# Attention and feed-forward over 32 batches: the loops on the engines written out

## The chip, the core and the metric

The kernel runs on one core of a Trainium2 chip. The metric is the device time of one execution in microseconds (us). The kernel before took 1850.11 us, the median of three runs between 1850.02 and 1850.15.

The core has engines with a program of their own each: TensorE (PE, matrix products; PEld is its loading of weights), VectorE (DVE), ScalarE (ACT), GpSimd (POOL) and SyncE (SP), which here issues all the DMAs. They meet at semaphores.

## The reference

For each of 32 batches, x and a context of 512 rows by 512 columns:

```python
xn  = layernorm(x)
q   = xn @ Wq.T + bq;  k = ctx @ Wk.T + bk;  v = ctx @ Wv.T + bv
x1  = x + softmax(q @ k.T) @ v
W2  = W + up_aux @ (lora_up @ (lora_down @ down_aux))
out = x1 + layernorm(x1) @ W2.T + b
```

## The kernel before

All products are made in a split form: each operand is kept as a high part and a remainder (names ending in _hi and _lo), and a product is three matmuls, hi by hi, hi by lo and lo by hi (lines L891 to L893, function `product`). The weights of q and k are multiplied into one matrix m ahead of the batches, and the low-rank update is added to W.

A batch is then five products of 512 by 512 by 512, each in four tiles j of 128 rows, each tile 12 matmuls of 128 by 128 by 512: g (the normalized x by m, into bank_gv), the scores (ctx by g, into bank_s), v (ctx by Wv, into bank_gv), the feed-forward product of the batch before (x1T by wf, into bank_af) and the output (pT by v, into bank_af). That makes 240 matmuls a batch. PE's order in a step is g, v(0), scores, v(1) to v(3), feed-forward of the batch before, output.

Three operands have to be turned: the normalized x, the probabilities p and the normalized x1. DVE transposes blocks of 32 by 32 in place (L651, tiles xn_blocks and rows_blocks), and SP moves the blocks to their places with DMAs (`move_blocks`, L251): 16 moves of 64 KB for each operand, 48 in a batch, into x1T_lo, xnT_lo and pT_lo, in this order. ACT makes the high part of what has landed (L403 for p, L412, L416) and DVE or POOL the remainder (L624 on DVE for p). SP also loads the next x (L234) and context (L241) and stores the result (L305).

At the end of a step DVE makes x1 from the output product (L724), its statistics (L727 to L733) and the first two transpositions of x1; it begins the next step with the third (`turn_x1(b - 1, 2)`), then the remainder of g's first tile (`lo_of_g`, L742), which empties the bank that PE needs for g's third tile. The last of DVE's operations that the first output tile waits for is the sum of the feed-forward result (`y_of`, L675, tile x_sb), which stands behind the four remainders of p.

Each engine's program is written by a function `step(third, slot, first, last)` for one batch; the buffers of x rotate through three slots. The function `every_batch(engine, step)` calls it: batch 0 apart, then a loop on the engine (`engine.Fori`, L223) of ten iterations with three batches each (1 and 2 of one third, 0 of the next), then batch 31 apart. Within the loop `t` is a register, so that the batch number, what a wait waits for and the place of a DMA in x, ctx and out are worked out by register instructions. Each of the five engines has its own loop.

Of the kernel before, what the change touches and what calls it, by code (L numbers as in the profile page):

```python
# [17 lines left out]
def xattn_ffn_kernel(nc, x, ctxT, wq, wk, wkT, wvT, wT, bq, bk_column, bk, bv, b_ffn,  # L18
                     lora_downT, lora_upT, down_aux, up_auxT, out):
    B, S, D = x.shape  # L20
# [9 lines left out]
    with ExitStack() as stack:  # L30
# [178 lines left out]
        def count(b, j):  # L209
            return b * NT + (j + 1)  # L210

        def tile(j):
            return slice(j * P, (j + 1) * P)

        def full(t):
            return t.bitcast(F32)
# [1 line left out]
        def spread(bank_):  # L218
            return bank_[:, :].rearrange("p (c q) -> p c q", c=NT)

        def every_batch(engine, step):
            step(0, 0, first=True)
            with engine.Fori(0, B // 3) as t:  # L223
                step(t, 1)
                step(t, 2)
                step(t + 1, 0)
            step(B // 3, 1, last=True)

        block = stack.enter_context(nc.Block())
# [1 line left out]
        @block.sync  # L231
        def _(sp):
            def load_x(b, slot, j):
                sp.dma_start(x_sb[:, slot, j, :], x[b, tile(j), :]).then_inc(x_in[j], DMA)  # L234

            def load_wqk(c):
                sp.dma_start(wq_raw[:, c, :], wq[tile(c), :]).then_inc(wqk_in[c], DMA)
                sp.dma_start(wk_raw[:, c, :], wk[tile(c), :]).then_inc(wqk_in[c], DMA)

            def load_ctx(b):  # L240
                sp.dma_start(ctx_raw[:, :, :], ctxT[b].rearrange("(c p) s -> p c s", p=P)  # L241
                             ).then_inc(ctx_in, DMA)

            def move_blocks(blocks, whole, landed):


                for a in range(NQ):
                    for d in range(NQ):
                        to = full(whole[d * Q:(d + 1) * Q, :, :]).rearrange(
                            "p c (j a r) -> p (c j) a r", j=NT, a=NQ)[:, :, a, :]  # L250
                        sp.dma_start(to, blocks[a * Q:(a + 1) * Q, d, :, :, :].rearrange("p c j r -> p (c j) r")  # L251
                                     ).then_inc(landed, DMA)

            load_x(0, 0, 0)
            load_x(0, 0, 1)
            load_wqk(0)
            load_x(0, 0, 2)
            load_x(0, 0, 3)
            for c in range(1, NT):
                load_wqk(c)  # L260
            sp.dma_start(bk_col[:, :], bk_column).then_inc(bk_col_in, DMA)
            sp.dma_start(ldT_sb[:, :], lora_downT).then_inc(lora_in, DMA)
            sp.dma_start(luT_sb[:, :], lora_upT).then_inc(lora_in, DMA)
            sp.dma_start(down_sb, down_aux).then_inc(lora_in, DMA)
            sp.dma_start(up_sb, up_auxT).then_inc(lora_in, DMA)
            sp.dma_start(bq_rows, bq).then_inc(wkT_in, DMA)
            sp.dma_start(bk_rows, bk).then_inc(wkT_in, DMA)
            sp.dma_start(wkT_raw, wkT.rearrange("(c p) e -> p c e", p=P)).then_inc(wkT_in, DMA)
            load_ctx(0)
            for e in range(NT):  # L270
                sp.wait_ge(wqk_lo_set[e], 2)
            sp.dma_start(wvT_raw, wvT.rearrange("(c p) e -> p c e", p=P)).then_inc(wv_in, DMA)
            sp.wait_ge(u_done, 1)
            sp.dma_start(wfT_raw, wT.rearrange("(c p) e -> p c e", p=P)).then_inc(wf_in, DMA)
            sp.wait_ge(g_bias_set, NT + 1)
            sp.dma_start(bv_rows[:, :], bv).then_inc(bias_in, DMA)
            sp.dma_start(b_rows[:, :], b_ffn).then_inc(bias_in, DMA)

            def step(third, slot, first=False, last=False):
                b = third * 3 + slot  # L280
                if not last:
                    if first:
                        sp.wait_ge(wf_lo_set, NT)
                    else:

                        sp.wait_ge(y_out, (b - 1) * NT * DMA + DMA)
                        sp.wait_ge(wv_lo_set, NT)
                    for j in range(NT):
                        load_x(b + 1, (slot + 1) % 3, j)
                    sp.wait_ge(ctx_lo_set, count(b, NT - 1))  # L290
                    load_ctx(b + 1)
                if not first:
                    sp.wait_ge(x1_turned, count(b - 1, NT - 1))
                    move_blocks(rows_blocks, x1T_lo, x1T_in)
                if not last:
                    sp.wait_ge(g_done, count(b, NT - 1))
                    sp.wait_ge(xn_turned, count(b, NT - 1))
                    move_blocks(xn_blocks, xnT_lo, xnT_in)
                if not first:
                    sp.wait_ge(p_turned, count(b - 1, NT - 1))  # L300
                    move_blocks(rows_blocks, pT_lo, pT_in)
                if not first:
                    for j in range(NT):
                        sp.wait_ge(y_set, count(b - 1, j))
                        sp.dma_start(out[b - 1, tile(j), :], x_sb[:, (slot + 2) % 3, j, :]).then_inc(y_out, DMA)  # L305

            every_batch(sp, step)
            for j in range(NT):
                sp.wait_ge(y_set, count(B - 1, j))
                sp.dma_start(out[B - 1, tile(j), :], x_sb[:, (B - 1) % 3, j, :]).then_inc(y_out, DMA)  # L310
            sp.wait_ge(y_out, DMA * (1 + B * NT))

        @block.scalar
        def _(act):
# [62 lines left out]
            def step(third, slot, first=False, last=False):  # L377
# [102 lines left out]
                norm_of_x1(b, slot, 0, last)  # L480
                norm_of_x1(b, slot, 1, last)

            every_batch(act, step)

            def last_hi_of_x1(j):
                act.wait_ge(last_x1T_done, j + 1)
# [10 lines left out]
        def _(pool):  # L497
# [76 lines left out]
            def step(third, slot, first=False, last=False):  # L574
# [35 lines left out]
                for j in range(NT):  # L610
                    rstd_of_x1(b, j)

            every_batch(pool, step)
            for j in range(NT):
                add_b(B - 1, (B - 1) % 3, j)

        @block.vector
        def _(dve):
# [250 lines left out]
                    turn_x1(b, 1)  # L869
                x1_and_its_stats(b, slot, 3)  # L870

            every_batch(dve, step)

            def last_lo_of_x1(j):
                dve.wait_ge(x1T_hi_set, count(B - 1, j))
# [9 lines left out]
        def _(pe):  # L885
# [150 lines left out]
                for j in range(NT):  # L1036
                    output(j)

            every_batch(pe, step)

            def last_x1T(j):
                pe.wait_ge(xn1_set, count(B - 1, j))
# [64 lines left out]
```

## Time and profile before

| | |
|---|---|
| median of three runs | 1850.11 us |
| profiled execution | 1853.33 us, its span 1851.5 us |
| PE busy | 1804.5 us, 97% of the span, 7820 matmuls |
| DVE busy | 1188.7 us, 64% |
| POOL, ACT busy | 965.7 us (52%), 745.3 us (40%) |
| DMA | 205.53 MB, mean 111 GB/s |

The time of the profiled execution includes what lies around its span, 1.83 us. The span runs from the first to the last instruction. Busy PE is time in which a matmul is under way; register, branch, semaphore and DMA-issuing instructions are not counted as busy. A releaser is what ended an engine's wait as far as the semaphores show; "issue" is time in which the engine waited for nothing that the profile shows. DMA queues carry the data (queue 1) and packets of kind "instruction".

### The profile page before, as it was taken

To read this page: it belongs to the slowest core of one execution; us is meant where nothing else is said; L and a number is where in the kernel's file an instruction comes from. 1 tells how busy PE (TensorE), PEld (TensorE's weight loads), DVE (VectorE), ACT (ScalarE), POOL (GpSimd) and SP (SyncE) were. 2 spreads that over 40 slices of the span, in tenths; PEclk is the share of its full clock that TensorE was granted. 3 is DMA by queue.
4 is the path that set the end of the run, shared out by engine and by line. 5 is a ranking of instruction groups with operands and counts; after the bars stand their busy time and mean duration, and the time that the engine had idled before them with its cause. 6 is when DMAs were issued, how large, how long until landed. Compare 5 with 4: busy or idle time off the path is not lost.

```text
span 1851.5 us, 26182 instructions
## 1 busy us (share of the span) xinstructions
PE 1804.5 (97%) x7820; PEld 1466.9 (79%) x7820; DVE 1188.7 (64%) x2713; ACT 745.3 (40%) x1313; POOL 965.7 (52%) x1094
## 2 busy tenths in 40 slices
PE   7989999999999999999999999999999999999998
PEld 5667887887888788788878887887888788788887
DVE  4756666666666666666666666666666666666654
ACT  4333344433344433344433444433344433344431
POOL 2355555555556455556555555555556455556551
PEclk8989999999999999999999999999999999999999
DMA  5144454554454444454545454554454444454522
GB/s 188 56 104 119 117 129 81 117 121 114 118 127 93 108 121 118 115 128 89 114 117 118 119 129 83 115 120 114 119 129 92 106 120 118 114 124 94 114 51 67
DMA packets 843236, 205.53 MB, mean 111 GB/s; under 512 B 790795, under 2 KB 790795, under 8 KB 843169
## 3 DMA queue, kind: packets, MB, share of 16 engines
q1 hardware_dynamic: 843168, 204.90, 47.3%
q14 instruction: 58, 0.47, 0.1%
q8 instruction: 10, 0.16, 0.0%
HBM read 73.71 MB, written 33.55 MB: 58 GB/s over the span
## 4 chain that ended last, share of the span: by engine, by line
PE 86%; DVE 5%; SPq 4%; issue 3%; DMA 1%; ACT 1%; POOL 1%; DVEq 0%; POOLq 0%; ACTq 0%
PE bank_af L891 12%; PE bank_af L893 11%; PE bank_af L892 11%; PE bank_gv L891 11%; PE bank_gv L893 10%; PE bank_gv L892 10%; PE bank_s L893 6%; PE bank_s L892 6%; PE bank_s L891 6%; SPq L251 4%; DVE rows_blocks L651 1%; DVE stats L632 1%; DVE gT_lo L742 1%; DVE pT_lo L624 1%; DVE x_sb L724 1%
## 5 line engine op out<-in xcount | busy, mean ns | idle before, releaser
L374 ACT ACTIVATE row<-x_sb,offset,rstd 128x512 f32<-128x512 f32 x128 | 104.1, 814 | 368.0 <-POOL offset L551 368.0
L547 POOL TENSOR_TENSOR rstd<-var_eps,minus_half 128x1 f32<-128x1 f32 x128 | 70.2, 549 | 307.0 <-DVE var_eps L731 307.0
L891 PE MATMUL bank_gv<-xnT_hi,m_hi 128*128 128x512 f32 x512 | 206.0, 402 | 23.6 <-DVE gT_lo L742 18.2
L532 POOL TENSOR_TENSOR ctx_lo<-ctx_raw,ctx_hi 128x512 fp32r<-128x512 f32 x128 | 163.7, 1301 | 101.0 <-DVE pT_lo L624 79.3
L891 PE MATMUL bank_af<-v_hi,pT_hi 128*128 128x512 f32 x512 | 201.2, 393 | 6.3 <-DVE v_lo L624 4.1
L891 PE MATMUL bank_gv<-wv_hi,ctx_hi 128*128 128x512 f32 x512 | 202.2, 395 | 2.5
L651 DVE STREAM_TRANSPOSE rows_blocks<-row 128x512 f32<-128x512 f32 x248 | 174.8, 705 | 45.1 <-ACT row L374 38.0
L542 POOL TENSOR_TENSOR x1T_lo<-x1T_lo,x1T_hi 128x512 fp32r<-128x512 f32 x124 | 157.7, 1294 | 87.3 <-ACT x1T_hi L412 87.1
L892 PE MATMUL bank_gv<-xnT_lo,m_hi 128*128 128x512 f32 x512 | 202.2, 395 | 0.0
L893 PE MATMUL bank_gv<-xnT_hi,m_lo 128*128 128x512 f32 x512 | 202.2, 395 | 0.0
L891 PE MATMUL bank_af<-wf_hi,x1T_hi 128*128 128x512 f32 x512 | 200.0, 391 | 1.9 <-DVE x1T_lo L624 1.9
L892 PE MATMUL bank_af<-v_lo,pT_hi 128*128 128x512 f32 x512 | 200.3, 391 | 0.0
L893 PE MATMUL bank_af<-v_hi,pT_lo 128*128 128x512 f32 x512 | 200.2, 391 | 0.0
L892 PE MATMUL bank_af<-wf_lo,x1T_hi 128*128 128x512 f32 x512 | 199.9, 390 | 0.0
L893 PE MATMUL bank_af<-wf_hi,x1T_lo 128*128 128x512 f32 x512 | 199.9, 390 | 0.0
L893 PE MATMUL bank_gv<-wv_hi,ctx_lo 128*128 128x512 f32 x512 | 199.6, 390 | 0.0
L892 PE MATMUL bank_gv<-wv_lo,ctx_hi 128*128 128x512 f32 x512 | 199.3, 389 | 0.0
L891 PE MATMUL bank_s<-ctx_hi,gT_hi 128*128 128x512 f32 x512 | 199.3, 389 | 0.0
L893 PE MATMUL bank_s<-ctx_hi,gT_lo 128*128 128x512 f32 x512 | 199.2, 389 | 0.0
L892 PE MATMUL bank_s<-ctx_lo,gT_hi 128*128 128x512 f32 x512 | 199.2, 389 | 0.0
L383 ACT ACTIVATE gT_hi<-bank_gv,g_bias 128x512 fp32r<-128x512 f32 x128 | 88.2, 689 | 242.8 <-PE bank_gv L893 242.8
L752 DVE TENSOR_REDUCE minus_top<-bank_s 128x1 f32<-128x512 f32 x128 | 88.4, 691 | 140.2 <-PE bank_s L893 140.2
(118 smaller groups left out, 3687.8 us busy)
## 6 DMA issues: line engine op xcount, KB each, us to landing
x_sb<-in_x SPq DMA_DIRECT2D x128, 256.0 KB, 3.3
ctx_raw<-in_ctxT SPq DMA_DIRECT2D x32, 1024.0 KB, 7.1
out<-x_sb SPq DMA_DIRECT2D x128, 256.0 KB, 2.0
xnT_lo<-xn_blocks SPq DMA_DIRECT2D x496, 64.0 KB, 2.1
x1T_lo<-rows_blocks SPq DMA_DIRECT2D x496, 64.0 KB, 2.1
pT_lo<-rows_blocks SPq DMA_DIRECT2D x496, 64.0 KB, 2.1
x_sb<-in_wq SPq DMA_DIRECT2D x4, 256.0 KB, 5.5
x_sb<-in_wk SPq DMA_DIRECT2D x4, 256.0 KB, 6.2
```

The lines of the kernel that those rows point to most:

```text
L251: sp.dma_start(to, blocks[a * Q:(a + 1) * Q, d, :, :, :].rearrange("p c j r -> p (c j) r")).then_inc(landed, DMA)
L374: act.activation(row[:, j % 2, :], x_sb[:, slot, j, :], ACT.Identity, bias=offset1[:, j:j + 1], scale=rstd1[:, j:j + 1]).then_inc(xn1_set, 1)
L383: act.activation(gT_hi[:, j, :], bank_gv[j % 2][:, :], ACT.Identity, bias=g_bias[:, j:j + 1]).then_inc(g_hi_set, 1)
L532: pool.tensor_tensor(ctx_lo[:, c, :], ctx_raw[:, c, :], full(ctx_hi[:, c, :]), ALU.subtract).then_inc(ctx_lo_set, 1)
L542: pool.tensor_tensor(x1T_lo[:, c, :], full(x1T_lo[:, c, :]), full(x1T_hi[:, c, :]), ALU.subtract).then_inc(x1T_lo_set, 1)
L547: pool.tensor_tensor(rstd1[:, j:j + 1], var_eps1[:, j:j + 1], minus_half[:, :], ALU.pow).then_inc(rstd1_set, 1)
L624: dve.tensor_tensor(lo, whole, full(hi), ALU.subtract).then_inc(done, 1)
L651: dve.transpose(blocks[:, :, :, j, :], source.rearrange("p (c d r) -> p d c r", d=NQ, r=Q)).then_inc(done, 1)
L752: dve.tensor_reduce(minus_top[:, j:j + 1], bank_s[j][:, :], AX_X, ALU.max, negate=True).then_inc(top_set, 1)
L891: pe.matmul(bank_[:, :], l_hi, r_hi, start=(c == 0), stop=False)
L892: pe.matmul(bank_[:, :], l_hi, r_lo, start=False, stop=False)
L893: last = pe.matmul(bank_[:, :], l_lo, r_hi, start=False, stop=(c == NT - 1))
```

## The change

`every_batch` is run by Python instead of the engine: it calls `step` 32 times with whole numbers. Batches 1 to 30 are written out one behind the other with the same instructions and waits, whose values and addresses are now constants; the loop counters, the jumps and the register arithmetic go. The five calls drop the engine:

```diff
-        def every_batch(engine, step):
+        def every_batch(step):
             step(0, 0, first=True)
-            with engine.Fori(0, B // 3) as t:
-                step(t, 1)
-                step(t, 2)
-                step(t + 1, 0)
+            for b in range(1, B - 1):
+                step(b // 3, b % 3)
             step(B // 3, 1, last=True)
...
-            every_batch(sp, step)
+            every_batch(step)
...
-            every_batch(dve, step)
+            every_batch(step)
...
-            every_batch(pe, step)
+            every_batch(step)
```

On DVE, the end of an iteration in the program before: the statistics of the last tile of x1, the step of the loop counter and the jump. Behind the jump stands here what follows the loop; an iteration that is not the last goes back to the transposition that opens the loop.

```order
L724 SCALAR_TENSOR_TENSOR x_sb<-bank_af,inv_sum,x_sb 128x512
L727 BN_STATS stats<-x_sb 128x6
L729 BN_AGGR mean_var<-stats 128x2
L731 TENSOR_SCALAR var_eps<-mean_var 128x1
L733 TENSOR_SCALAR minus_mean<-mean_var 128x1
L223 REGISTER_ALU
L223 COMPARE_AND_BRANCH
```

The same place of DVE in the changed program, behind batch 3 (the lines have moved up by two): the third transposition of x1 and the remainder of g follow at once.

```order
L722 SCALAR_TENSOR_TENSOR x_sb<-bank_af,inv_sum,x_sb 128x512
L725 BN_STATS stats<-x_sb 128x6
L727 BN_AGGR mean_var<-stats 128x2
L729 TENSOR_SCALAR var_eps<-mean_var 128x1
L731 TENSOR_SCALAR minus_mean<-mean_var 128x1
L649 STREAM_TRANSPOSE rows_blocks<-row 128x16x32
L740 SCALAR_TENSOR_TENSOR gT_lo<-bank_gv,g_bias,gT_hi 128x512
```

The order of the operations is the same; the register step and the jump between them are gone.

On SP, a stretch of the loop before, from the third store of a batch to the first load of the next; the rows named ISA and REGISTER_ALU are register instructions.

```order
L304 REGISTER_ALU
L305 ISA
L305 DMA out<-x_sb 128x512
L305 ISA
L305 DMA out<-x_sb 128x512
L286 ISA
L234 ISA
L234 DMA x_sb<-in_x 128x512
```

The stretch of SP in the changed program that holds the same place, from the moves of p on; each DMA has its place as a constant:

```order
L249 DMA pT_lo<-rows_blocks 32x16x32 x16
L303 DMA out<-x_sb 128x512 x4
L232 DMA x_sb<-in_x 128x512 x4
L239 DMA ctx_raw<-in_ctxT 128x4x512
L249 DMA x1T_lo<-rows_blocks 32x16x32 x16
L249 DMA xnT_lo<-xn_blocks 32x16x32 x16
```

The DMAs and their order are the same; the register instructions between them are gone. The rows of a program (equal neighbours merged) go from 1288 to 7745 on PE, from 412 to 2259 on DVE, from 150 to 539 on ACT, from 159 to 620 on POOL and from 112 to 212 on SP.

## Rows read from the trace of the kernel before

**Rows 1.** The page's head and its chain of waits, by engine.

```profile
span 1851.5 us, 26182 instructions
PE 86%; DVE 5%; SPq 4%; issue 3%; DMA 1%; ACT 1%; POOL 1%; DVEq 0%; POOLq 0%; ACTq 0%
```

**Rows 2.** Busy time in stretches that begin with a batch's first matmul.

```profile
core 0: us, PE busy (x) PEld busy (x) DVE busy (x) ACT busy (x) POOL busy (x), PEclk, DMA share, GB/s
388.90:443.75 54.85, 54.77 (x241) 44.89 (x240) 36.57 (x85) 22.77 (x40) 30.11 (x35) 1.00 0.51 117
443.75:500.65 56.90, 55.29 (x241) 44.81 (x240) 36.49 (x85) 22.77 (x40) 30.13 (x35) 1.00 0.47 109
...
1666.70:1721.56 54.86, 54.79 (x242) 44.89 (x240) 36.58 (x85) 22.78 (x40) 30.12 (x35) 1.00 0.51 118
165.64:221.55 55.91, 55.04 (x241) 44.81 (x240) 36.47 (x85) 22.82 (x40) 30.10 (x35) 1.00 0.50 113
221.55:277.10 55.55, 55.10 (x241) 44.81 (x240) 36.59 (x85) 22.78 (x40) 30.10 (x35) 1.00 0.50 114
```

**Rows 3.** Chain in order of time: start us, us, what; first and last of nine.

```profile
279.36 2.80 issue
...
1612.09 2.73 issue
```

**Rows 4.** Timeline of DVE, 443 to 451: start, us, operation [idle before, releaser].

```profile
445.93 0.14 DVE L733 TENSOR_SCALAR minus_mean<-mean_var 128x1 f32<-128x1 f32 x1
448.88 0.71 DVE L651 STREAM_TRANSPOSE rows_blocks<-row 128x512 f32<-128x512 f32 x1 [2.81 <-ACT row L374]
```

**Rows 5.** DMA queues, 446.50 to 448.90: packets, MB, share of 16 engines.

```profile
q14 instruction: 1, 0.01, 1.2%
```

**Rows 6.** Timeline of PE, 448.9 to 454.8, the first wait.

```profile
450.28 0.50 PE L891 MATMUL bank_gv<-xnT_hi,m_hi 128*128 128x512 f32 x1 [0.93 <-DVE gT_lo L742]
```

**Rows 7.** Timelines of DVE and PE, 374 to 379, an undisturbed batch.

```profile
377.02 0.68 DVE L675 TENSOR_TENSOR x_sb<-bank_af,x_sb 128x512 f32<-128x512 f32 x1
...
377.79 0.39 PE L893 MATMUL bank_af<-wf_hi,x1T_lo 128*128 128x512 f32 x1
378.02 0.39 PE L891 MATMUL bank_af<-v_hi,pT_hi 128*128 128x512 f32 x1
```

**Rows 8.** DMA queues, 165.64 to 277.10.

```profile
q8 instruction: 4, 0.07, 0.3%
```

**Rows 9.** DMA queues, 277.10 to 1776.40, all queues.

```profile
q1 hardware_dynamic: 728573, 167.92, 48.9%
q14 instruction: 45, 0.37, 0.1%
```

**Rows 10.** Chain in order of time, issues of block moves and one landing.

```profile
198.03 1.77 SPq L251
...
235.39 1.92 SPq L251
256.89 1.12 SPq L251
...
1813.70 3.06 DMA pT_lo<-rows_blocks
```

**Rows 11.** DMA queues, 256.50 to 256.80.

```profile
q8 instruction: 1, 0.02, 20.0%
```

**Rows 12.** Timeline of SP: block moves, disturbed and undisturbed.

```profile
249.47 11.23 SPq L251 DMA_DIRECT2D pT_lo<-rows_blocks  x16
...
359.40 1.30 SPq L251 DMA_DIRECT2D xnT_lo<-xn_blocks  x2
361.76 10.68 SPq L251 DMA_DIRECT2D pT_lo<-rows_blocks  x16
```

**Rows 13.** Timelines of DVE and PE, 262 to 267, the disturbed batch.

```profile
265.31 1.28 DVE L675 TENSOR_TENSOR x_sb<-bank_af,x_sb 128x512 f32<-128x512 f32 x2
...
266.05 0.50 PE L891 MATMUL bank_af<-v_hi,pT_hi 128*128 128x512 f32 x1 [0.36 <-DVE x_sb L675]
```

More of the change, by code:

```diff
@@ L481, in step @@
                 norm_of_x1(b, slot, 1, last)
-            every_batch(act, step)
+            every_batch(step)
             def last_hi_of_x1(j):
@@ L611, in step @@
                     rstd_of_x1(b, j)
-            every_batch(pool, step)
+            every_batch(step)
             for j in range(NT):
@@ L870, in step @@
                 x1_and_its_stats(b, slot, 3)
-            every_batch(dve, step)
+            every_batch(step)
             def last_lo_of_x1(j):
@@ L1037, in step @@
                     output(j)
-            every_batch(pe, step)
+            every_batch(step)
             def last_x1T(j):
```

## The prediction

> **What bounds the kernel now.** I read the first part of the page and the chain of waits first: the chain runs over PE for 86% of the span [rows 1], so a change is worth only what it does to PE's idle time. Then I cut the span into stretches that begin with a batch's first matmul and asked for the busy time of each [rows 2]. The reader is to see two lengths. A batch takes 54.85 us (388.90; 54.86 at 1666.70), with PE busy for 54.8 us of it at the full granted clock; every third batch takes 56.90 us (443.75). The long ones are the batches in which the engines jump back to the start of the loop. The two batches of the first pass, from 165.64 to 277.10, are different again, 55.91 and 55.55 us.
>
> The chain in order of time says what the third batch waits for: nine pieces named "issue" of 2.73 to 2.80 us, 166.6 us apart, which is three batches [rows 3]. The rows of DVE around one of them show the place [rows 4]: the last small operation of the iteration (L733) starts at 445.93 and takes 0.14, and the transposition that opens the next iteration starts only at 448.88, 2.81 us later. The releaser named is ACT, but the piece of the chain is "issue": DVE waited for nothing that was late, it had no instruction. In the stretch around it one packet of kind "instruction" arrives on queue 14 [rows 5]. PE runs on until it needs the bank that DVE has to empty, and idles 0.93 us there [rows 6].
>
> **What the change removes: the jump back.** Nine of the ten iterations end in a jump that is taken. Each costs its batch 56.90 - 54.85 = 2.05 us [rows 2], less than the 2.8 us DVE loses, since PE has some 0.8 us of work in hand. 9 x 2.05 = 18.45 us. What is late next when DVE does not stop? The batches without a jump are that case, with the same instructions: 54.85 us. So I take the whole 2.05. The ends for this term are 9 x 0.93 = 8.4 us (only the idle of the first wait [rows 6]) and 9 x 2.80 = 25.2 us (all of DVE's pause [rows 3]); the two lengths of a batch measure the thing itself and I stay with them.
>
> A rule speaks against a gain of this size. The Trainium skill (Advanced Engine Details and Errata, Control Flow Timing) gives about 108 ns for a compare-and-branch, by which nine jumps on one engine would be an estimated 1.0 us and the time about 1849. The row of 2.81 us on DVE is against it as the whole price of a jump here.
>
> **The register operations.** The loop computes wait values and addresses in registers; they stand between the DMAs of SP and between operations of the other engines. They all go. I cost this at nothing: the edge-free batches contain them, and PE is busy for 54.77 of 54.85 us there, so engines other than PE have nothing to give back. The cover is PE's own stream; from above the gain is bounded by the 0.08 us a batch that PE is not busy, plus the slow starts inside its busy time. A matmul starts every 0.227 us (377.79 to 378.02 in [rows 7] is 0.23), 240 of them are 54.5, so 0.3 us a batch or 9 us in all is the most; from below nothing, since taking an operation away delays nobody.
>
> **What the change adds: the program has to be fetched all the way.** Queue 8 carries packets of kind "instruction" of 16 KB. Four of them (0.07 MB) fall in the two batches from 165.64 to 277.10 [rows 8], none from 277.10 to 1776.40, while the loop repeats: there only queue 14 has any [rows 9]. I read this as PE's program: it is the longest, it is fetched while it is new, and its loop stays loaded. Written out, every batch is new: two packets a batch, so some 54 more for the 27 batches 4 to 30. Queue 14 had five packets of 8 KB per iteration (45 in nine, 0.37 MB [rows 9]) and will have about as many, as the code of the four other engines is read once instead of one part again and again. These cost nothing that can be seen: they are spread over 27 batches, and those without a jump agree to 0.01 us [rows 2].
>
> The 16 KB packets do cost something. SP issues the sixteen 64 KB block moves of the probabilities (L251, pT_lo) in 10.68 us in an undisturbed batch (361.76), 0.67 us each, and in 11.23 us in a disturbed one (249.47) [rows 12]. Single issues of the first pass take 1.77 (198.03), 1.92 (235.39) and 1.12 us (256.89) [rows 10], the last of them with one packet of queue 8 just ahead of it [rows 11]. This is the one place where SP is near the limit: PE's first output product waits for DVE's work behind the last move. Undisturbed, DVE starts its last operation of that chain (L675) at 377.02 and PE its product at 378.02, without idling [rows 7]. Disturbed, it is 265.31 and 266.05, with 0.36 us idle [rows 13]: 0.74 us is the least distance, so the reserve is 1.00 - 0.74 = 0.26 us. Everything beyond it is PE's loss.
>
> The price of one such packet: the two disturbed batches of the first pass are 1.06 and 0.70 us longer than 54.85 [rows 2], each with one of its two packets in these moves. A packet that falls behind the last issue delays only its landing (3.06 us at 1813.70 [rows 10], where the usual landing is 2.1 us by the page) and costs less. The two issues stretched within the probability moves are 1.77 - 0.67 = 1.10 and 1.12 - 0.67 = 0.45 us too long, 0.78 in the mean, of which the reserve takes 0.26 and 0.52 are left. The excess of the two batches, 0.88 in the mean, is the other measure; it also holds slow starts behind the wait. I take 0.56 us, near the former, because packets at the edge of the moves pay in part. How many hit? The time from the first of these moves to the last landing is 10.7 + 2.1 = 12.8 us, 23% of a batch. Nothing ties a packet to a place in the batch, so I let them drift evenly over it: 54 x 0.23 = 12.6 hits, x 0.56 = 7.0 us. Packets elsewhere lengthen the moves of x1T_lo and xnT_lo, whose readers come later: SP is through with xnT_lo at 360.70 and waits about 1 us before the first probability move at 361.76 (359.40 + 1.30) [rows 12]. The ends: 0 (every packet inside a reserve) and 0.88 us a batch, the mean excess of the two first-pass batches, 27 x 0.88 = 23.8 us.
>
> On this a second rule can be weighed. The Trainium skill (Runtime: NRT & Kernel Launch, Instruction fetch mechanics) says that straight code is fetched ahead, and that crossing into the next block is mostly hidden. [...]
>
> **The sum.** Against the profiled execution: span 1851.50 - 18.45 + 7.0 = 1840.05; 1.83 us lie around the span (1853.33 in all), so 1841.9. That execution is 3.22 us over the median of the runs, 1850.11. Median to median: 1838.7 us.
>
> **The rivals.**
> 1. The fetch is hidden: packets drift clear of the probability moves or are smaller than the reserve. 1850.11 - 18.45 = 1831.7. For it: 77% of a batch lies outside these moves, and 0.26 us of each hit is free. Against: both first-pass batches paid.
> 2. The fetch costs every batch what it cost the first two: PE's fetch falls into the moves again and again, because both follow PE's own progress. Price 0.88 us a batch, 27 batches: 1850.11 - 18.45 + 23.8 = 1855.5, slower by 0.3%. It decides against the change from 18.45 / 27 = 0.68 us a batch on. For it: all the batches seen with fresh code paid about that. Against: there are two, and their packets lay at different places.
> 3. The jump is not what DVE stops for (the change doesn't do what it says): only the instruction itself goes, and another pause takes its place, as a wait for ACT's row, which the idle time of [rows 4] names. 9 x 0.1 to 0.3: 1848 to 1849. Against it: the nine "issue" pieces at a constant distance of three batches.
>
> **How the numbers follow.** Forecast 0.66, with a range of its own from 1834 to 1844. Rival 1 0.14, rival 2 0.11, rival 3 0.03, and 0.06 for a fetch price between the forecast and rival 2 that about cancels the gain. What a measurement of this kernel tells from no change is about 0.2%, 3.7 us. Faster (under 1846.4): 0.66 + 0.14 = 0.80; within: 0.03 + 0.06 = 0.09; slower: 0.11. The range goes down to 1830, past rival 1 with a little of the register gain, and up to 1846, a fetch price of twice the forecast's; it leaves out the rest.
>
> **What would show it.** In the profile after: no "issue" pieces of 2.7 us on the chain; batches of 54.85 us where no queue-8 packet touches the probability moves, 55.4 to 55.9 where one does; some 60 packets on queue 8; some ten stretched issues among the pT_lo moves. The prediction is wrong if DVE still stops for 2 us and more at places three batches or one batch apart, if PE idles before a matmul that waits for nobody (its code late), or if the batches without a hit are not 54.85.

## The result and the profile after

The changed kernel took 1840.24 us (median of six runs, 1835.90 to 1842.80), the kernel before 1849.32 us beside it (six runs, 1847.71 to 1850.15). The ratio is 0.9952, with a 95% interval from 0.9939 to 0.9965: 0.5% faster, 9.1 us between the medians. Forecast were 1838.7 us and 11.4 us.

The execution that was profiled is the fastest of the six, 1835.9 us with a span of 1834.0, so the two profiles lie further apart than the medians. I cut both spans in three with the view of busy time by stretch: up to the first matmul of batch 4, batches 4 to 30, and the rest. Columns are the stretch, its length, busy time (and instructions) of PE, PEld, DVE, ACT and POOL, the granted clock of PE, the DMA share and GB/s. The kernel before:

```profile
0.00:277.10 277.10, 251.78 (x1036) 199.12 (x1037) 168.36 (x378) 110.82 (x199) 128.17 (x149) 0.94 0.46 119
277.10:1776.40 1499.30, 1483.24 (x6482) 1211.30 (x6480) 986.80 (x2269) 614.95 (x1080) 813.49 (x919) 1.00 0.49 112
1776.40:1851.54 75.14, 69.50 (x305) 56.51 (x303) 33.56 (x68) 19.52 (x34) 24.08 (x28) 0.98 0.24 57
```

The changed kernel:

```profile
0.00:272.31 272.31, 246.34 (x1037) 195.07 (x1038) 168.02 (x378) 110.63 (x199) 128.07 (x149) 0.96 0.47 121
272.31:1761.38 1489.07, 1481.96 (x6481) 1211.03 (x6480) 987.58 (x2269) 615.07 (x1080) 812.64 (x919) 1.00 0.50 114
1761.38:1834.04 72.66, 67.56 (x305) 55.53 (x303) 33.63 (x68) 19.49 (x34) 24.10 (x28) 1.00 0.25 58
```

In the 27 batches of the middle the clock is at its full level in both and the work is the same; they became 10.23 us shorter. That stretch is what the rest of this document compares. The outer two differ by 4.8 and 2.5 us, and there the granted clock differs too (0.94 and 0.96, 0.98 and 1.00).

The batches of the middle, to be held against [rows 2]:

```profile
382.13:436.97 54.84, 54.75 (x241) 44.91 (x240) 36.57 (x85) 22.77 (x40) 30.12 (x35) 1.00 0.47 101
...
656.47:712.28 55.81, 55.03 (x241) 44.81 (x240) 36.47 (x85) 22.77 (x40) 30.07 (x35) 1.00 0.50 114
823.51:879.49 55.98, 55.04 (x242) 44.82 (x241) 36.58 (x85) 22.77 (x40) 30.11 (x35) 1.00 0.50 114
1209.09:1265.25 56.16, 55.03 (x241) 44.83 (x240) 36.48 (x85) 22.78 (x40) 30.08 (x35) 1.00 0.50 115
```

The 56.9 us at every third place are gone. Nineteen of the 27 batches take 54.83 to 55.09 us, one takes 55.22, and seven take 55.29 to 56.16. On DVE the end of one batch and the start of the next now look like this, where [rows 4] had 2.81 us between the same two operations:

```profile
436.42 0.14 DVE L731 TENSOR_SCALAR minus_mean<-mean_var 128x1 f32<-128x1 f32 x1
436.48 0.70 DVE L649 STREAM_TRANSPOSE rows_blocks<-row 128x512 f32<-128x512 f32 x1
```

The DMA queues of the page show what came in for it: queue 8 has 62 packets (ten before), queue 14 has 65 (58 before).

```profile
q8 instruction: 62, 1.02, 0.2%
q14 instruction: 65, 0.53, 0.1%
```

The longest of the seven batches, the one from 1209.09, holds the whole chain that the prediction describes. Each view has a line of it: one packet of queue 8 among the moves of the probabilities, fifteen of these moves in 11.48 us instead of 10.1 (fifteen times 0.67), DVE's last sum, and PE idle until it is done. These are the DMA queues from 1239.4 to 1240, and the timelines of SP, DVE and PE:

```profile
q8 instruction: 1, 0.02, 16.3%
...
1237.42 11.48 SPq L249 DMA_DIRECT2D pT_lo<-rows_blocks  x15
...
1253.50 0.68 DVE L673 TENSOR_TENSOR x_sb<-bank_af,x_sb 128x512 f32<-128x512 f32 x1
...
1254.24 0.50 PE L889 MATMUL bank_af<-v_hi,pT_hi 128*128 128x512 f32 x1 [1.03 <-DVE x_sb L673]
```

The distance from DVE's sum to PE's matmul is 0.74 us, as in [rows 13]. The table of waits over the whole span says the same by groups: us in total, times, longest. Before, PE's weight loads waited above all for the remainder of g (the jump):

```profile
PEld bank_gv L891 <- DVE gT_lo L742: 30.4, 39, 4.8
...
PEld bank_af L891 <- DVE x_sb L675: 3.9, 4, 1.2
```

After, that wait is down by 20 us and the one for the sum behind the probability moves is up, from 4 times to 18:

```profile
PEld bank_af L889 <- DVE x_sb L673: 12.2, 18, 1.4
PEld bank_gv L889 <- DVE gT_lo L740: 10.8, 30, 4.8
```

These are idle times of the weight loads, which run ahead of the matmuls; they are not to be added to the lengths of batches.

### The profile page after: what moved, and what is told of

Read it like the earlier page. It is cut to its first block and busy times, and to the rows that moved or that the text cites. A ratio compares the mean times of both kernels' runs of the same rounds, so it can differ in the third digit from the quotient of the medians.

```text
span 1834.0 us, 24313 instructions
## 1 busy us (share of the span) xinstructions
PE 1795.9 (98%) x7820; PEld 1461.6 (80%) x7820; DVE 1189.2 (65%) x2713; ACT 745.2 (41%) x1313; POOL 964.8 (53%) x1094
```

## The experiments

Theory A is the prediction's: the gain is DVE's pause at its jumps, the cost is PE's program, whose packets stretch SP's moves of the probabilities. For each kernel below the line with the length of batches 4 to 30 is from the view of busy time by stretch; 1499.30 us is the kernel before and 1489.07 the changed one.

### Only DVE written out (e1)

```diff
-            every_batch(dve, step)
+            every_batch_written(step)
```

Here and below `every_batch_written(step)` is the changed kernel's function, which stands beside the old one.

> Only DVE's loop is written out; PE, ACT, POOL and SP keep theirs. Theory A (the gain of the change is DVE's pause at its nine jumps, 2.05 us of PE each, and its cost is PE's program, fetched all the way on queue 8): all of the gain and none of the cost. Batches 4 to 30 take 54.85 us each, 1481 us in all against 1499.3 before; queue 8 stays at ten packets; the time is 18.4 us under the kernel before, about 1831. Theory B (the gain comes from all five loops, with their register operations): only a part of it here, 1838 to 1845.

Measured: 1832.10 us (median of four), ratio 0.9898 (0.9882 to 0.9915). Queue 8 has ten packets.

```profile
274.47:1755.92 1481.45, 1478.64 (x6482) 1211.91 (x6480) 987.97 (x2269) 615.36 (x1080) 814.45 (x919) 1.00 0.50 113
```

The whole gain comes with DVE alone: 17.85 us less in the middle stretch, 1.98 us for each jump. Written out everywhere the kernel is 8 us slower than this one. Theory B falls.

Three of the 27 batches are 0.14 to 0.19 us longer than the others, among them the one from 439.02. Its DVE rows show a small pause between two operations that usually follow within 0.22 us (in the kernel before 289.17 and 289.38), here 448.99 and 449.39:

```profile
448.99 0.18 DVE L640 BATCH_NORM_AGGREGATE mean_var<-stats 128x2 f32<-128x6 f32 x1
449.39 0.15 DVE L642 TENSOR_SCALAR var_eps<-mean_var 128x1 f32<-128x1 f32 x1 [0.22 <-DVE mean_var L640]
```

### Only PE written out (e2)

```diff
-            every_batch(pe, step)
+            every_batch_written(step)
```

> Only PE's loop is written out. Theory A: the nine pauses of DVE stay, and 52 packets on queue 8 are added, of which some stretch the moves of the probabilities: 8 us over the kernel before, about 1857, with ten batches of 56.9 us and more, and others of 55.5 to 56. Theory B (PE gains from its own jump and register operations going, and its fetch is hidden): the same as before or some us faster, 1840 to 1850.

Measured: 1857.04 us (median of five), ratio 1.0039 (1.0025 to 1.0053), slower. Queue 8 has 62 packets, so it carries PE's program. The middle stretch, and its longest batch, which holds a jump and a packet among the moves:

```profile
273.82:1782.59 1508.77, 1487.04 (x6482) 1210.31 (x6480) 986.91 (x2269) 615.23 (x1080) 814.25 (x919) 1.00 0.49 112
...
1279.02:1337.35 58.33, 55.58 (x241) 44.73 (x240) 36.41 (x85) 22.78 (x40) 30.18 (x35) 1.00 0.47 105
```

9.47 us more than before: the cost alone, without the gain. Spread over the 27 batches it is 0.35 us each. The table of waits has both groups at their full size, the jump's and the packets':

```profile
PEld bank_gv L897 <- DVE gT_lo L748: 30.2, 39, 4.0
...
PEld bank_af L897 <- DVE x_sb L681: 13.0, 15, 1.5
```

### All written out, the reserve made larger (e3)

```diff
                     y_of(b - 1, past_slot, 1)
-                    for c in range(NT):
-                        lo_of_p(c)
+                    lo_of_p(0)
+                    lo_of_p(1)
                     y_of(b - 1, past_slot, 2)
+                    lo_of_p(2)
+                    lo_of_p(3)
                     y_of(b - 1, past_slot, 3)
```

> The changed kernel, with one order changed on DVE: the third sum of the feed-forward result (y_of 2, which PE's first output tile waits for) stands behind the second remainder of p instead of the fourth. That takes it two operations, 1.2 us, out of the chain behind the last move, so the reserve grows from 0.26 to about 1.4 us. Theory A: the stretched moves stay on SP, but PE no longer idles for them; batches 4 to 30 take 54.85 to 54.95 us each, 8 us less than the changed kernel, about 1832. Rival C (the fetch costs PE by another way than this wait, as its own starving or slower matmuls): no difference to the changed kernel, 1840.

Measured: 1827.52 us (median of four), ratio 0.9881 (0.9864 to 0.9897). The middle stretch, then one batch by the timelines of SP, DVE and PE:

```profile
271.45:1752.48 1481.03, 1478.06 (x6481) 1212.23 (x6480) 987.30 (x2269) 614.96 (x1080) 812.56 (x919) 1.00 0.50 114
...
1231.71 11.64 SPq L249 DMA_DIRECT2D pT_lo<-rows_blocks  x16
...
1246.73 0.68 DVE L673 TENSOR_TENSOR x_sb<-bank_af,x_sb 128x512 f32<-128x512 f32 x1
...
1247.97 0.39 PE L891 MATMUL bank_af<-v_hi,pT_hi 128*128 128x512 f32 x1
```

The moves are as stretched as before (11.64 us for sixteen, 10.68 undisturbed), with 62 packets on queue 8. But the sum that PE waits for now starts 1.24 us ahead of the matmul, and PE does not idle. It is so in every batch: in 24 of the 27 PE begins its output product 43.95 to 43.97 us after the batch's first matmul, and in the other three, in which DVE pauses as in e1, 0.14 to 0.19 us later. The 8.04 us between this kernel and the changed one thus went through this one wait. Not all of them are PE's packets, since the larger reserve takes up other small delays too: the changed kernel is 7.55 us over e6 below, which differs from it in PE's loop alone. Rival C falls.

### The jump moved to where DVE idles (e4)

The body of DVE's `step` is cut in two ahead of `x1_and_its_stats(b, slot, 0)`, and the loop runs from cut to cut:

```diff
-            every_batch(dve, step)
+            step(0, 0, first=True)
+            step(0, 1, tail=False)
+            with dve.Fori(0, B // 3 - 1) as t:
+                step(t, 1, head=False)
+                step(t, 2)
+                step(t + 1, 0)
+                step(t + 1, 1, tail=False)
+            step(B // 3 - 1, 1, head=False)
+            step(B // 3 - 1, 2)
+            step(B // 3, 0)
+            step(B // 3, 1, last=True)
```

> All five loops stay. DVE's loop is turned: it begins and ends ahead of the first x1 of a batch (L724), where DVE idles 2.08 us in any case, instead of ahead of the third transposition of x1; its first and last part are written out, so it runs nine iterations with eight jumps. Theory A: the pauses of 2.8 us are still on DVE, but PE loses nothing, since DVE is late by 0.7 us only with a tile that PE does not wait for at once: all 27 batches at 54.85 to 55.0 us, the time 17 to 18.4 us under the kernel before, 1831 to 1833. Rival D (a jump costs PE its 2 us wherever it stands): eight long batches remain, 1847.

Measured: 1830.21 us (median of four), ratio 0.9894 (0.9877 to 0.9910). The middle stretch, then DVE's first x1 of a batch with a jump ahead of it and of one without:

```profile
272.33:1753.29 1480.96, 1478.53 (x6482) 1212.04 (x6480) 987.72 (x2269) 615.12 (x1080) 814.75 (x919) 1.00 0.49 114
...
319.90 0.75 DVE L724 SCALAR_TENSOR_TENSOR x_sb<-bank_af,inv_sum,x_sb 128x512 f32<-128x512 f32 x1 [2.70 <-PE bank_af L905]
...
428.97 0.75 DVE L724 SCALAR_TENSOR_TENSOR x_sb<-bank_af,inv_sum,x_sb 128x512 f32<-128x512 f32 x1 [2.08 <-PE bank_af L905]
```

DVE idles 2.08 us there anyway; with the jump it is 2.70, so the jump makes it 0.62 us late with that tile, and PE is not held up at all: the middle stretch is as short as with no jump. The pause costs by its place. Rival D falls.

### The order of e3 alone (e5)

The diff of e3 on the kernel before, with all loops.

> The kernel before, all loops kept, with the one order of e3 changed on DVE (the third feed-forward sum behind the second remainder of p). A control for e3. Theory A (e3 gained because PE's program packets no longer reach PE): there are no such packets in batches 4 to 30 here, so these keep 54.85 and 56.90 us; only the two first-pass batches and the last one, where packets hit, lose their idle time, 2 to 3 us: 1847. Rival E (the order is faster by itself, whatever is fetched): 8 us or more, 1841 or less.

Measured: 1847.25 us (median of ten), ratio 0.9988 (0.9978 to 0.9998), 2.2 us. The middle stretch, and the two batches of the first pass, 55.91 and 55.55 us in [rows 2]:

```profile
269.41:1768.72 1499.31, 1483.23 (x6482) 1211.62 (x6481) 986.66 (x2269) 614.96 (x1080) 813.25 (x919) 1.00 0.49 112
...
159.72:214.55 54.83, 54.73 (x241) 44.90 (x240) 36.48 (x85) 22.78 (x40) 30.10 (x35) 1.00 0.49 114
214.55:269.41 54.86, 54.75 (x241) 44.90 (x240) 36.59 (x85) 22.78 (x40) 30.09 (x35) 1.00 0.51 118
```

Where no packets of PE come, the order is worth nothing (1499.31 against 1499.30). It takes away the excess of the first pass and nothing else. So e3's gain over the changed kernel comes from delays that the written-out programs bring, above all PE's packets, and the excess of the first-pass batches, from which the prediction took its price, went through the same wait. Rival E falls.

### All but PE written out (e6)

```diff
-            every_batch(dve, step)
+            every_batch_written(step)
...
-            every_batch(act, step)
+            every_batch_written(step)
...
-            every_batch(pool, step)
+            every_batch_written(step)
...
-            every_batch(sp, step)
+            every_batch_written(step)
```

> DVE, ACT, POOL and SP written out, PE's loop kept. Theory A: as e1, since the loops and register operations of ACT, POOL and SP stand beside PE's work: batches 4 to 30 at 54.85 us, queue 8 with ten packets, queue 14 with about 65, 1830 to 1833. Theory B (register operations are worth something): under 1828. Rival F (more packets on queue 14, 8 KB each, also disturb the moves): some batches of 55.1 us and more, 1835 and over.

Measured: 1831.70 us (median of four), ratio 0.9898 (0.9881 to 0.9914).

```profile
274.67:1756.19 1481.52, 1478.48 (x6481) 1211.76 (x6480) 987.68 (x2269) 615.47 (x1080) 813.42 (x919) 1.00 0.49 114
```

That is e1 to 0.07 us, with 65 packets on queue 14 where e1 has 34. The register operations and jumps of ACT, POOL and SP are worth nothing here on balance. Under the balance are small things that cancel: several batches take 54.81 us where e1's take 54.85, and three (5, 18 and 29) take 54.98 to 55.02, since SP, now in straight code, stands still for 0.33 us among the moves of the probabilities. No batch is over 55.02 us, so the 8 KB packets cost PE nothing that shows. Rival F falls, and theory B again.

### DVE written out with the order of e3 (e7)

> DVE's loop written out as in e1, and the order of e3. Theory A: no jump of DVE, no packets of PE in batches 4 to 30, and the packets of the first pass and the end no longer reach PE: 2 to 3 us under e1, level with e3, 1827 to 1830. If e3's lead over e1 is due to something else that comes with PE, ACT, POOL and SP written out, this one stays near e1, 1832.

Measured: 1827.28 us (median of four), ratio 0.9883 (0.9866 to 0.9899): level with e3, below e1.

```profile
269.45:1750.57 1481.12, 1478.16 (x6481) 1212.18 (x6480) 987.53 (x2269) 615.25 (x1080) 813.72 (x919) 1.00 0.49 114
```

### Loops of six batches on DVE and POOL (e8)

```diff
+        def every_batch_by_six(engine, step):
+            step(0, 0, first=True)
+            with engine.Fori(0, B // 6) as t:
+                step(t * 2, 1)
+                step(t * 2, 2)
+                step(t * 2 + 1, 0)
+                step(t * 2 + 1, 1)
+                step(t * 2 + 1, 2)
+                step(t * 2 + 2, 0)
+            step(B // 3, 1, last=True)
...
-            every_batch(pool, step)
+            every_batch_by_six(pool, step)
...
-            every_batch(dve, step)
+            every_batch_by_six(dve, step)
```

> The kernel before with loops of six batches in place of three on DVE and POOL (five iterations, four jumps; the bodies double to 707 and 320 program entries); PE, ACT and SP as before. Theory A (2 us of PE for each jump of DVE, by count): four long batches in place of nine, batches 4 to 30 at 1481.4 + 4 x 2.0 = 1489.4 us, the time 10 us under the kernel before, 1839. It also tells what the length of a body does: if DVE stops because the start of a long body has to be fetched again, POOL's jump, 0.25 us in the loop of three, becomes a pause of about 2.8 us too, and queue 14 gets more packets in the iterations; if DVE is a special case, POOL keeps 0.25 us.

Measured: 1840.51 us (median of four), ratio 0.9953 (0.9936 to 0.9969). The middle stretch, one of the four "issue" pieces of the chain, and POOL's line in the table of waits:

```profile
275.02:1765.03 1490.01, 1481.36 (x6481) 1211.40 (x6480) 987.63 (x2269) 615.38 (x1080) 814.12 (x919) 1.00 0.49 113
...
441.85 2.79 issue
...
POOL x_sb L573 <- issue: 1.1, 4, 0.3
```

1490.01 is 8.56 us over e1's 1481.45 for four jumps, 2.14 each: the gain goes by the number of DVE's jumps. But POOL's four jumps still take 0.3 us at most with a body of 320 entries. By the words of the expectation that spoke against the length of the body and for DVE as a special case; it could also be that 320 entries are still too few, which the next run asks.

### Loops of fifteen batches on ACT, POOL and SP (e10)

As e8's function, with `Fori(0, 2)` and five times three steps in the body, for ACT, POOL and SP; DVE as in e1.

> DVE written out as in e1, PE's loop of three batches kept, and ACT, POOL and SP in loops of fifteen batches (two iterations, one jump each, bodies of 815, 785 and 1072 program entries). It asks what makes a jump dear. Theory G (the length of the body: the start of a long one has to be fetched again): ACT, POOL and SP, whose jumps take 0.24 to 0.27 us with bodies of 165 to 320 entries, each pause some 2.8 us at their one jump, with a packet on queue 14 at that time. Theory H (DVE is a special case): they stay at 0.25 us. The time is that of e1 plus at most 2 to 3 us, 1830 to 1835, in both cases.

Measured: 1831.61 us (median of two), ratio 0.9908 (0.9879 to 0.9936). POOL's and ACT's lines in the table of waits, and the DMA queues in POOL's pause, from 933.8 to 936.6:

```profile
ACT row L389 <- issue: 3.9, 1, 3.9
POOL x_sb L577 <- issue: 2.7, 1, 2.7
...
q14 instruction: 1, 0.01, 1.1%
```

With bodies of 785, 815 and 1072 entries POOL pauses 2.7 us, ACT 3.9 us and SP 2.8 us (from 921.33, the end of its branch, to its next instruction at 924.15) at their one jump, where shorter bodies gave 0.3. One packet of queue 14 begins in each of the three pauses, as it does in DVE's [rows 5]. Theory G holds, and DVE is no special case: a jump is dear where the body is long. That the start of a long body is no longer held at the engine by the time of the jump, and is fetched again, is the reading that fits the packet in each pause. POOL's 320 entries were short enough and DVE's 359 too long; whether the limit is the same on both engines, and where between them it lies, these runs do not show. The reading agrees with the Trainium skill (Runtime: NRT & Kernel Launch, Instruction fetch mechanics), which says that a taken branch to a target outside the part held at the engine has to wait for its fetch. PE's loop, 763 entries if a matmul and its weight load count as one (720 of them), stays held, as its queue says, which is silent for nine iterations in [rows 9].

### The moved jump with the order of e3 (e9)

> All loops kept, DVE's turned as in e4, and the order of e3. A version meant to be as fast as e3 and e7 with the short program of the kernel before. Theory A: batches 4 to 30 at 54.85 us, 1481 in all, as e4; the first pass and the last batch without idle time for the packets, 2 to 3 us under e4: 1827 to 1828.5.

Measured: 1827.93 us (median of four), ratio 0.9886 (0.9870 to 0.9903). Batches 4 to 30 take 1481.13 us. Three versions are thus level at 1827 to 1828 us, 12 to 13 us under the changed kernel: e3, e7 and e9. Two of them keep PE's loop, and e9 keeps all five.

## Why the prediction came out as it did

The sign and the range held, and so did the two mechanisms, DVE's pause and PE's packets. That the second term came near its size is in part luck. The steps, one by one:

- **The jump, 18.45 us.** Measured 17.85 us (e1 against before). That DVE's pause is the whole gain, that nothing else is late behind it and that the price per jump is 2 us are shown by e1, e4 and e8. Most of the 0.6 us that lack are small pauses of DVE in new code, three of 0.14 to 0.19 us. The prediction had taken straight code on DVE to be free.
- **The register operations, nothing.** e6 against e1 gives 0.07 us, the balance of the small things named there.
- **PE's packets, 7.0 us.** Measured 7.55 us (the changed kernel against e6, 1489.07 and 1481.52). The sum is near, its factors are not. Forecast were 12.6 hits of 0.56 us (12.0 by the trace, where from the first issue to the last landing it is 12.15 us and not 12.8, since the 2.1 us to landing count from an issue's start). Nine packets began between the first of the moves and the last landing, in batches 11 to 14 and 21 to 25. They made their batches 0.23 to 1.32 us longer, 6.8 us in all or 0.75 each; seven of these are the late batches above. Fewer hits, each dearer, about made up for each other. The hits came in groups, since the packets drift slowly: from batch 11 to batch 14 the one that hit moved from 30.2 to 37.9 us behind the batch's first matmul, and in batches 15 to 17 it stood at 45.5 to 46.9, clear of the moves.
- **Packets elsewhere, nothing.** This step failed. In batch 30 of the changed kernel a packet fell on the moves of xnT_lo: sixteen took 12.04 us (from 1722.27) instead of 10.68. That is more than the reserve of 1 us ahead of the probabilities, whose moves began 0.34 us late, and the batch took 55.09 us, where the same batch of e6 takes 54.84. What is left of the 7.55 us beside the nine hits is some 0.8 us. By the prediction's own sign (batches without a hit that are not 54.85) this was a miss: nine of the 18 batches without a hit took 54.90 to 55.22 us, by such packets, by DVE's pauses or by SP's.
- **A packet behind the last issue, which was to cost less.** It can cost as much as any. In batch 25 of the changed kernel it stretched none of the sixteen issues and cost 0.45 us; in the batch of e2 from 834.13 the sixteen moves were issued in 10.71 us, a packet came at 872.3, and the batch still took 55.90 us, 1.05 too long. The row at 1813.70, which the prediction read as such a case, is another: there the sixteen issues took 11.59 us, so its packet fell among them.
- **Queue 8 at some 60 packets, queue 14 about as before.** 62, and 65 for 58.
- **The sum.** Forecast 11.4 us less; the middle stretch of the profiles gives 10.23, the medians 9.1. What the medians lack against the middle stretch, 1.1 us, I cannot place: it lies in the runs without a profile. The profile of the changed kernel is of its fastest run, whose PE had a higher mean granted clock (0.993) than the other five (0.990 to 0.992), and the two profiles differ in that respect at the start:

```profile
0.00:128.00 128.00, 104.52 (x394) 79.13 (x395) 72.74 (x160) 50.26 (x91) 50.19 (x60) 0.87 0.40 118
...
0.00:128.00 128.00, 103.33 (x413) 78.56 (x414) 74.44 (x163) 53.49 (x98) 52.85 (x63) 0.91 0.42 121
```

The first line is the kernel before, the second the changed one. In these 128 us PE waits often, for the weights and for the first batch, and the clock falls to the lower level in stretches; both run the same operations there. In the profiles of the eight kernels without the order of e3 it took between 272.3 and 277.1 us to reach batch 4. Two single profiles can thus lie some 5 us apart by their starts alone.

Of the rivals, the first (fetch hidden) is refuted by e3 and e2, the second (0.88 us in every batch) by the many batches of 54.84 us, the third (another pause takes the jump's place) by e1. PE's loop written out alone does make the kernel 0.4% slower (e2), but its 0.35 us a batch is well under the 0.88 of the second rival. The third rival's price has a slip: 9 x 0.3 us would give 1847.4, not 1848.

## What to carry to other kernels

Look at each engine's loop by itself: a jump is cheap where the body is short and dear where it is long (0.25 us and 2.7 to 3.9 us here), and a dear one costs only if it stands where someone waits for that engine. Writing out the loop of the engine that pays is enough, and moving the jump into idle time does as well; writing out the engine with the longest program adds a steady fetch, which shares the DMAs with the kernel's own transfers. Where a chain through DMAs has little reserve, find what stands needlessly behind it: here one operation moved up by two places was worth as much as leaving the program small.

## What the runs showed that I had not expected

In the changed kernel a 16 KB packet of program is on the way for 0.9 to 1.7 us and lengthens a block move's issue on SP by 0.3 to 1.4 us. Three of the issues that an 8 KB packet meets in e6 (450.44, 612.02 and 1558.25) take 0.77 to 0.80 us instead of 0.63, which the reserve takes up.

Straight code is not free either. DVE pauses some 0.2 us now and then (448.99 to 449.39 in e1), at the same batches in e1, e3 and the changed kernel. SP, written out in e6, stands still for some 0.33 us between two moves at 363.54, 611.38, 727.77 and 843.63. The trace says what these places have in common. In order of time they stand at SP's instructions 335, 591, 719 and 847, and the three pauses of e1 at DVE's 831, 2111 and 2879: on each engine whole multiples of 128 apart. Behind each of them a packet of 8 KB on queue 14 begins within 1.1 us. So they are steps of 128 instructions through a straight program. Many other steps of DVE leave no pause in the trace.
